# One unrolled block for embedding and attention, with the residual rows kept in SBUF

## What was changed

The blocks of embedding and attention become one, with no loop in it: all 22 tiles and 11 pairs are written out. The residual row is kept in SBUF, where it is no longer stored and loaded back, and GpSimd adds the output bias to it in place after the normalization has read it. Four buffers instead of eight hold the patches. The copy of a pair's tokens that the value projection read is gone; it reads them where they are. The two tiles of a pair share one gating step. The order of the work in a pair is a new one on TensorE, ScalarE and VectorE. For eight of the twelve heads VectorE still subtracts the row maximum before the exponential. For the last four, ScalarE takes the scores from PSUM and adds the negated, scaled maximum as its bias, head by head. The expert weights of the first layer are loaded during the attention, the 64-row half into the space of the embedding and the 128-row half into that of tokens and residual rows, and most of their splits are made there. GpSimd makes none of these splits any more.

The core of the diff, with declarations, semaphores and helpers that keep their work left out:

```diff
--- before.py
+++ after.py
-    resid_rows = nc.dram_tensor("resid", [NPAD, D], fp32).ap()
...
-        xparts = tokens[:, 0:4 * NPAD].rearrange("p (n t) -> p n t", n=4)
-        xp = tokens[:, :].bitcast(fp32r)[:, 0:4 * NPAD].rearrange("p (n t) -> p n t", n=4)
-        NX = 8
+        xparts = xpar[:, :].rearrange("p (i n t) -> p i n t", i=NIT, n=4)
+        xp = xpar[:, :].bitcast(fp32r).rearrange("p (i n t) -> p i n t", i=NIT, n=4)
+        res = [resid[0:TT, t * D:(t + 1) * D] for t in range(NT)]
+        w1a = w1as[:, 0:EF].rearrange("p (e f) -> p e f", e=E)
+        w1ah = w1as[:, :].bitcast(fp32r)[:, EF:2 * EF]
+        NX = 4
...
+                for n in range(NX - 1):
                     load_x(n)
+                sp.dma_start(wtop, w_qkv[0:P, :]).then_inc(ld_wtop, 16)
+                sp.dma_start(braw, b_qkv.rearrange("(p k) -> p k", p=96)).then_inc(ld_bqkv, 16)
+                load_x(NX - 1)
+                for r in range(2):
+                    sp.dma_start(wlow[r * D1:(r + 1) * D1, :], w_qkv[P:D, :]).then_inc(ld_wlow, 16)
+                for n in range(NX, NIT):
+                    sp.wait_ge(emb_done, 2 * (n - NX) + 2)
+                    load_x(n)
+                    if n == NX:
+                        sp.wait_ge(bhl_done, 1)
+                        for m in range(2):
+                            sp.dma_start(bqkv_split[m, :].rearrange("(p k) -> p k", p=96), bhl[:, m, :]).then_inc(bhl_w, 16)
...
+                sp.wait_ge(emb_done, NT)
+                sp.wait_ge(h_done, NT)
+                sp.wait_ge(res_done, NT)
+                sp.wait_ge(wbias, 1)
+                sp.wait_ge(const_dve, 1)
+                for r in range(2):
+                    sp.dma_start(w1b[r * D1:(r + 1) * D1, :, :], w1[P:D, :, :]).then_inc(ld_w1b, 16)
                 for t in range(NT):
...
-                        act.dma_start(resid_rows[t * TT:(t + 1) * TT, :], hbo[t % NR][:, :]).then_inc(resid_w[t % NR], 16)
...
+                def weights_low(m):
+                    pool.wait_ge(whi_done, m + 1)
+                    cols = slice(m % 3 * HD, (m % 3 + 1) * HD)
+                    if m < 3:
+                        pool.tensor_tensor(wp[:, WLO, cols], wtop[:, cols],
+                                           wpraw[:, WHI, cols], ALU.subtract).then_inc(wlo_done, 1)
+                    else:
+                        pool.tensor_tensor(wp[0:D1, WL1, cols], wlow[0:D1, cols],
+                                           wpraw[0:D1, WHH, cols], ALU.subtract).then_inc(wlo_done, 1)
+                def residual(t):
+                    pool.wait_ge(xn_done, t + 1)
+                    pool.tensor_tensor(res[t], res[t], bo, ALU.add).then_inc(res_done, 1)
+                def rstd_a(t):
+                    j = t % 2
+                    pool.wait_ge(mva_done, t + 1)
+                    pool.tensor_scalar(vea[j][:, :], mva[j][:, 1:2], EPS, None, ALU.add).then_inc(vea_done, 1)
+                    pool.wait_ge(vea_done, t + 1)
+                    pool.tensor_tensor(rsa[j][:, :], vea[j][:, :], mhalf[:, :], ALU.pow).then_inc(rsa_done, 1)
...
+                for t in range(NT):
+                    rstd_a(t)
+                    if t >= 1:
+                        residual(t - 1)
+                    if 4 <= t < 10:
+                        weights_low(t - 4)
+                residual(NT - 1)
+                rstd_b(0)
+                for i in range(NIT):
+                    rstd_b(2 * i + 1)
+                    row_copies(i)
+                    if i < LASTP:
+                        rstd_b(2 * i + 2)
+                    send_rows(i)
                 for p in range(2):
...
-                def probs(i, j):
-                    act.wait_ge(sub_done, i * 2 + (j + 2))
-                    nc.scalar.activation(pr[j][:, :, :], pr[j][:, :, :], ACT.Exp, scale=DH ** -0.5).then_inc(exp_done, 1)
...
+                def exp(t):
+                    j = t % 2
+                    act.wait_ge(nmx_done, t + 1)
+                    for n in range(HB):
+                        nc.scalar.activation(pr[j][:, 2 * HB + n, :], bank[4][0:TT, n * TT:(n + 1) * TT], ACT.Exp,
+                                             bias=nmx[j][:, n:n + 1], scale=DH ** -0.5)
+                    act.wait_ge(sub_done, t + 1)
+                    nc.scalar.activation(pr[j][:, 0:2 * HB, :], pr[j][:, 0:2 * HB, :], ACT.Exp, scale=DH ** -0.5).then_inc(exp_done, 1)
...
+                    nc.scalar.activation(el[:, :, :], dl[:, :, :], ACT.Exp).then_inc(el_done, 1)
                 def high_b(e):
+                    act.wait_ge(ld_w1b, 32)
                     nc.scalar.copy(w1bh[:, e * F:(e + 1) * F], w1b[:, e, :]).then_inc(hib_done, 1)
+                def high_a(e, tiles, residuals=0):
+                    act.wait_ge(ld_w1a, 16)
+                    act.wait_ge(v_full, 2 * tiles)
+                    if residuals:
+                        act.wait_ge(h2_done, residuals)
                     nc.scalar.copy(w1ah[:, e * F:(e + 1) * F], w1a[:, e, :]).then_inc(hia_done, 1)
...
+                for t in range(NT):
+                    tokens_high(t)
+                    if 2 <= t < 8:
+                        weights_high(t - 2)
+                act.wait_ge(bhl_in, 16)
+                nc.scalar.copy(wp[D1:D1 + 2, WL1, :], wlow[D1:D1 + 2, :]).then_inc(wbias, 1)
+                for c in range(HC):
+                    qk_evac(0, c)
+                v_evac(0)
+                exp(0)
+                for i in range(NIT):
+                    t0, t1 = 2 * i, 2 * i + 1
+                    more = i < LASTP
+                    if more:
+                        qk_evac(i + 1, 0)
+                    pt_evac(t0, 0)
+                    pt_evac(t0, 1)
+                    if more:
+                        qk_evac(i + 1, 1)
+                    exp(t1)
+                    if not more:
+                        v_evac(t1)
+                    pt_evac(t0, 2)
+                    if more:
+                        qk_evac(i + 1, 2)
+                        qk_evac(i + 1, 3)
+                        qk_evac(i + 1, 4)
+                    if i >= 1:
+                        x2_evac(i - 1)
+                    if more:
+                        qk_evac(i + 1, 5)
+                    zt_evac(t0, 0)
+                    zt_evac(t0, 1)
+                    if i >= 1:
+                        gate_exp(i - 1)
+                    if 1 <= i <= 8:
+                        high_b(i - 1)
+                    if more:
+                        v_evac(t1)
+                    else:
                         act.dma_start(w2s[:, :, :, :], w2[:, :, :, :]).then_inc(ld_w2, 16)
+                        high_a(3, NT)
+                    pt_evac(t1, 0)
+                    pt_evac(t1, 1)
+                    if more:
+                        exp(t1 + 1)
+                    pt_evac(t1, 2)
+                    if more:
+                        v_evac(t1 + 1)
+                    zt_evac(t1, 0)
+                    zt_evac(t1, 1)
+                    if i == 8:
+                        high_a(0, 16)
+                        high_a(5, 16, 6)
+                        high_a(6, 16, 10)
+                    if i == 9:
+                        high_a(7, 16, 14)
+                        high_a(1, 18)
+                        high_a(2, 20)
+                high_a(4, NT, 2)
+                x2_evac(LASTP)
+                gate_exp(LASTP)
...
+                def embed_out(t):
+                    j = t % 2
+                    dve.wait_ge(emb_done, t + 1)
+                    nc.vector.tensor_tensor(res[t], bank[4 + j][0:TT, 0:D], rowb, ALU.add).then_inc(h_done, 1)
+                    dve.wait_ge(h_done, t + 1)
+                    link(nc.vector.bn_stats(sta[j][:, :], res[t]))
+                    nc.vector.bn_aggr(mva[j][:, :], sta[j][:, :]).then_inc(mva_done, 1)
+                def embed_norm(t):
+                    j = t % 2
+                    dve.wait_ge(rsa_done, t + 1)
+                    dve.wait_ge(mva_done, t + 1)
+                    if t >= 2:
+                        dve.wait_ge(lt_done, t - 1)
+                    nc.vector.tensor_scalar(xn[j][:, :], res[t], mva[j][:, 0:1], rsa[j][:, 0:1],
+                                            ALU.subtract, ALU.mult).then_inc(xn_done, 1)
...
-                def sub_max(i, j):
-                    dve.wait_ge(scored, i * 2 + (j + 1))
+                def sub_max(t):
+                    j = t % 2
+                    dve.wait_ge(scored, t + 1)
                     for g in range(NG):
                         sv = bank[2 + g][0:TT, 0:HB * TT].rearrange("q (h k) -> q h k", h=HB)
                         last = nc.vector.reduce_max(mx[j][:, g * HB:(g + 1) * HB], sv, AX.X)
+                    link(last)
+                    nc.vector.tensor_scalar(nmx[j][:, :], mx[j][:, 2 * HB:H], -DH ** -0.5, None, ALU.mult).then_inc(nmx_done, 1)
+                    for g in range(2):
```

(229 more changed lines are left out.)

999 lines of the change are left out of this document (312 added, 687 removed).

## The program it belongs to

```python
h = patches @ tok_W.T + tok_b                    # patches 768 wide, h 192 wide
h = concatenate([cls_tok, h], axis=1)            # (64, 37, 192)

n = layernorm(h)
q, k, v = n @ W_Q + b_Q, n @ W_K + b_K, n @ W_V + b_V        # 12 heads of 64
s = where(causal, q @ k.T / sqrt(64), -1e5)
h = h + softmax(s) @ v @ W_O + b_O

n = layernorm(h)
probs = softmax(n @ gate_w + gate_b)             # 8 experts
topk_probs, topk_idx = top_k(probs, 2); topk_probs /= sum(topk_probs)
y_e = gelu(n @ w1[e] + b1[e]) @ w2[e] + b2[e]    # 192 -> 768 -> 192
h = h + sum of topk_probs * y_e over the two experts
```

## The kernel as it stood

| | |
|---|---|
| time, median of three runs | 631.47 us |
| time of the profiled execution | 632.06 us |
| its span | 630.1 us |
| TensorE busy | 547.9 us (87%) |
| VectorE busy | 386.0 us (61%) |
| ScalarE busy | 240.3 us (38%) |
| GpSimd busy | 227.4 us (36%) |
| mean granted TensorE clock | 0.936 |

### One profiled run, no edit

One profiled execution on the slowest core, in us unless ns is written; L12 is line 12 of the kernel. 1 busy time (PEld: TensorE's weight loads), 2 busy tenths in 40 slices (PEclk: granted clock), 3 DMA queues, 4 the chain that ended last, 5 costly groups with the idle time before them and its releaser, 6 DMA issues. The chain is left out here.

```text
span 630.1 us, 14618 instructions
## 1 busy us (share of the span) xinstructions
PE 547.9 (87%) x4334; PEld 519.1 (82%) x4335; DVE 386.0 (61%) x1240; ACT 240.3 (38%) x575; POOL 227.4 (36%) x304
## 2 busy tenths in 40 slices
PE   5547968999999999999999971089999999999992
PEld 5547956998999989999999861079999999999992
DVE  2326735497787877977868788644555545455540
ACT  1221233453654635536536382023333333333330
POOL 5258620015244153252441536303232333323232
PEclk9859979999999999999999976569999999999997
DMA  9951139201011010110110360203223232332321
GB/s 324 269 209 34 40 123 282 46 12 45 6 40 31 13 44 15 29 43 3 43 31 16 79 281 23 72 20 46 43 44 44 41 46 39 45 43 44 44 32 19
DMA packets 31284, 42.56 MB, mean 68 GB/s; under 512 B 7854, under 2 KB 28054, under 8 KB 30614
## 3 DMA queue, kind: packets, MB, share of 16 engines
q1 hardware_dynamic: 16062, 27.14, 14.9%
q0 software_dynamic: 11968, 8.09, 9.6%
q10 hardware_dynamic: 3228, 6.99, 3.1%
HBM read 29.37 MB, written 12.75 MB: 67 GB/s over the span
## 5 line engine op out<-in xcount | busy, mean ns | idle before, releaser
L1168 POOL DMA_INDIRECT out<-yout,idx x44 | 67.8, 1542 | 152.7 <-issue 98.2
L1316 PE MATMUL bank<-w2s,hidt 128*128 x528 | 93.1, 326 | 0.8 <-ACT hidt L1190 0.8
L556 POOL DMA_INDIRECT queue<-xr,sli x44 | 63.7, 1448 | 80.7 <-issue 80.4
L942 PE MATMUL bank<-tokens,wp 128*128 (+3 forms) x660 | 87.7, 286 | 3.6 <-ACTq L681 3.6
L1316 PEld LDWEIGHTS bank<-w2s,hidt 128*128 128x128 f32 x528 | 87.6, 190 | 1.0 <-issue 1.0
L942 PEld LDWEIGHTS bank<-tokens,wp 128*128 128x128 f32 (+1 forms) x660 | 79.9, 196 | 5.2 <-issue 3.8
L1248 DVE TENSOR_TENSOR ysum<-bank,b2s 128x192 f32<-128x192 f32 x44 | 15.7, 358 | 97.2 <-PE bank L1316 97.2
L1183 ACT ACTIVATE hid<-bank 128x384 f32<-128x384 f32 x88 | 38.4, 488 | 66.1 <-PE bank L1298 66.1
L365 PE MATMUL bank<-w1s 128*111 128x192 f32 x264 | 52.9, 358 | 6.7 <-DMA w1s<-in_xt 6.7
L365 PEld LDWEIGHTS bank<-w1s 128*111 128x111 f32 x264 | 48.1, 198 | 6.8 <-issue 6.4
L608 ACT COPY qk<-bank 128x444 f32<-128x444 f32 x66 | 34.9, 529 | 38.8 <-PE bank L942 38.8
(11 more groups left out here) (155 smaller groups left out, 1086.2 us busy)
## 6 DMA issues: line engine op xcount, KB each, us to landing
w1s<-in_xt SPq DMA_DIRECT2D x11, 666.0 KB, 14.5
w2s<-in_w ACTq DMA_DIRECT2D x1, 4608.0 KB, 15.0
xq<-queue SPq DMA_DIRECT2D x44, 97.0 KB, 1.9
w1s<-in_w SPq DMA_DIRECT2D x1, 3072.0 KB, 11.8
w1s<-in_w SPq DMA_DIRECT2D x2, 1536.0 KB, 20.8
resid<-hbo ACTq DMA_DIRECT2D x22, 83.2 KB
hb<-resid SPq DMA_DIRECT2D x21, 83.2 KB
out<-h SPq DMA_DIRECT2D x21, 83.2 KB
```

The lines of the kernel that those rows point to most:

```text
L556: nc.gpsimd.indirect_dma_start(out=queue[:, :], out_offset=bass.IndirectOffsetOnAxis(sli[p][j][0:rows, k:k + 1], 0), in_=xr[p][j][k][0:row ...
L942: last = mm(o, *(pair[::-1] if x_stationary else pair), start=(n == 0), stop=(n == len(steps) - 1))
L1168: nc.gpsimd.indirect_dma_start(out=acc[:, :], out_offset=bass.IndirectOffsetOnAxis(idx[u][:, :], 0), in_=yout[u][:, :], in_offset=None, bo ...
L1316: last = mm(bank[7][:, 0:D], hidt[:, k, :], w2_f[:, bass.ds(e * (KH * D) + k * D, D)], start=(k == 0), stop=(k == KH - 1))
```

## On the chip

Change in run time: +1.6%.

The changed kernel takes 642.91 us (median of four runs, 640.55 to 643.18), the kernel before 632.12 us: a ratio of 1.0164, 95% interval 1.0133 to 1.0195. The profiled execution has a span of 641.1 us, before 630.1. It is slower by 11 us where some 28 us less were forecast, and outside the range.

A forecast was written before the change was run, and what follows sets the result against it. TensorE was taken to bound the attention, with gains only at the two ends: 631.5 - 13 (embedding) - 5 (block boundary) - 12 (end of attention) = 601.5 us, put at 603 for the rstd wait, range 590 to 618.

The forecast's parts named there:

- The store of the residual rows: Embedding: with the rows kept in SBUF, the waits behind GpSimd's residual store go, minus 13 us.
- side risk worth 1.5 us: Embedding: the rstd wait inside every VectorE tile turn may lose some gain again; 603 said instead of 601.5 us.
- The block boundary: From 80 to 90 us, TensorE's gap at late bias, block boundary and token copy: minus 5 of 6.3 us.
- The attention: About 96 to 345 us: TensorE is busy throughout, so nothing counted, but for perhaps 2 us of stalls either way.
- strongest counter-case of the forecast: Attention: ScalarE's new order stalls TensorE some 3.5 us in each of 11 pairs, about 640 us; slower given 0.04.
- The end of the attention: From 370 us: about eight of VectorE's thirteen weight splits move into the attention, minus 10, and 2 for clock: minus 12.

## Afterwards

### Why the prediction was wrong

603 us were forecast, 28.5 less than before, and 642.9 were measured, 11 more.

**The main cause: the bias rows make the first addition 15.7 us late.** The forecast looked only at what the change takes away and put what it moves at nothing. The two loads of 111 bias rows of 768 bytes went from SyncE's queue, behind the first patches, to ScalarE's queue, a move that the description of the change does not name. The changed kernel issues them by 2 us, but VectorE could not make its first addition until 26.6 us (10.9 us before), and from 10 to 20 us VectorE, ScalarE and GpSimd did nothing at all. With these two loads alone put back the kernel took 626.0 us, not 642.9, which is 0.9912 of the kernel before: without this one move the change is faster.

It is neither the queue nor the shape alone, but the two together. With the loads left on ScalarE's queue but cut into 96 and 15 rows the kernel took 626.9 us and made its first addition at 11.9 us; in 111 rows on SyncE's queue they were in time as well. In the changed kernel ScalarE's queue moved 63 rows in 5 us, 12.6 a us, beside 384 packets (1.90 MB) of SyncE's, of which 339 were large and 45 had under 512 bytes; in the new shape it moved 252 packets in the same time.

The Trainium skill offers an explanation for both halves. By "DMA: Bandwidth & Descriptors", section "Why a DMA increments its semaphore by 16 and not by 1", a DMA runs on the largest number of engines up to 16 that divides the slowest dimension of both of its sides: 111 rows would lie on 3 of the 16, 96 on 16 and 15 on 15. By the section "Queues, rings and completion order", each engine takes turns between the queues, a packet of several descriptors at a time. An estimate from that page's 3 engines: 12.6 rows a us are one per 0.24 us and engine, and the 339 large packets on 16 full engines took 5 x 16 / 339 = 0.24 us each, so that one small row passes for each large packet. The rates of the trace agree with this, and the cut into 96 and 15 rows shows that on this queue the shape decides. The engine of each packet was not read, so that the rows lay on 3 engines, and the taking of turns, are not shown.

**The store of the residual rows: right, but half of it was taken back.** The forecast said that 13 us of waits behind the stores of residual rows would go. They went: none is left in the trace. But from the first to the last addition of the 22 tiles it took 61.4 us after 69.2, only 7.8 less. The forecast named the reason as a side risk worth 1.5 us: VectorE now normalizes a tile in the same turn in which it sums it up, and so waits for GpSimd's rstd 22 times, 15.7 us in all. With the normalization one turn later, and the bias rows on SyncE's queue, the additions took 52.1 us and the kernel 615.7 us, 10.3 less than with the bias rows alone. So the step was mis-sized: with the turn's order as before the additions gain 17.1 us (69.2 less 52.1), and the new order takes 9.5 of them back (61.6 less 52.1), not 1.5. No run puts the store back alone, so how much of the 17.1 us is its own is not shown.

**The block boundary: 5 us forecast, 0.6 measured.** From the last addition to the first projection it takes 6.6 us, before 7.2. The forecast put the gap down to the late bias, the boundary and the token copy. The boundary and the copy went, and the gap stayed. What is left is the chain of the last tile and behind it ScalarE's copy of the late bias, 2.11 us on two partitions in both kernels, for which TensorE's weight loads wait 3.2 us in the changed one; the granted clock is 0.50 from 90 to 100 us. No run takes this copy away, so its share is not shown.

**The attention: right in the sum, not quite in the reason.** TensorE was held to be the limit there, with nothing to gain. From the first projection to the last score it took 270.1 us before and 269.4 after. But with GpSimd's rstd put ahead of its sends of rows the changed kernel took 265.2 us there, so some 4 us of the 269.4 were stalls behind GpSimd's order. The exponentials are no cause either way: with them as before the kernel took 642.75 us against 642.91. The strongest counter-case of the forecast, that the new order of ScalarE stalls TensorE in each pair, did not happen. The time did end on the other side, by a cause that the forecast did not name; that its figure for this case, about 640 us, lies near the measured one is luck.

**The end of the attention: a gain of 12 us forecast, 4.7 lost.** The forecast counted eight of the thirteen splits of weights that VectorE makes at the end as leaving it. The eight of the 64-row half did leave, but the three that GpSimd had made came over to VectorE, and from the last score on VectorE still makes eight in the changed kernel. From the last score to the first queued rows it takes 57.0 us, before 52.3. The forecast read VectorE's busy time as its path and did not look at the order on GpSimd. There, one gating step for both tiles of a pair makes four sends of rows in a row, and the rstd of the next tile stands behind them. GpSimd in the last pair of the changed kernel (start, us, engine, line, what, idle before it):

```profile
365.57 2.94 POOL L365 DMA_INDIRECT queue<-xr,sli  x1 [4.95 <-issue]
368.82 1.38 POOL L365 DMA_INDIRECT queue<-xr,sli  x1 [0.30 <-issue]
370.50 1.36 POOL L365 DMA_INDIRECT queue<-xr,sli  x1 [0.30 <-issue]
372.17 1.36 POOL L365 DMA_INDIRECT queue<-xr,sli  x1 [0.30 <-issue]
373.56 0.24 POOL L346 TENSOR_SCALAR veb<-mvb 111x1 f32<-111x1 f32 x1
373.89 0.57 POOL L348 TENSOR_TENSOR rsb<-veb,mhalf 111x1 f32<-111x1 f32 x1
```

VectorE at the same time, with the three splits ahead of the row maxima, and then waiting for that rstd:

```profile
364.46 2.69 DVE L688 TENSOR_TENSOR w1as<-w1as 128x768 fp32r<-128x768 f32 x3
367.07 1.67 DVE L602 TENSOR_REDUCE mx<-bank 111x4 f32<-111x444 f32 x3
...
370.68 0.18 DVE L630 BATCH_NORM_AGGREGATE mvb<-stb 111x2 f32<-111x6 f32 x1
...
374.56 0.38 DVE L638 TENSOR_SCALAR xr<-h,mvb,rsb 111x192 f32<-111x192 f32 x1 [1.76 <-POOL rsb L348]
```

and TensorE, which has no projections of a next pair to fill with:

```profile
368.80 0.55 PE L879 MATMUL bank<-ident,pr 111*111 111x111 f32 x4
374.99 0.45 PE L912 MATMUL bank<-ident,xr 111*128 111x111 f32 x1 [5.64 <-DVE xr L638]
```

The statistics are ready at 370.9 us and GpSimd takes them up at 373.6, behind four sends of 1.4 to 2.9 us. In the kernel before only two sends stood ahead of that rstd: its statistics were ready at 374.7 us and it started at 375.9. TensorE stands for 5.6 us and then runs at a granted clock of 0.50, its lower level, 1.2 GHz:

```profile
370.00:375.00 5.00, 0.01 (x1) 0.01 (x1) 3.00 (x7) 2.14 (x5) 3.74 (x6) 0.84 0.28 64
375.00:380.00 5.00, 4.33 (x32) 3.90 (x34) 2.78 (x12) 0.58 (x2) 1.89 (x2) 0.50 0.04 15
380.00:385.00 5.00, 4.46 (x23) 4.09 (x22) 0.00 (x0) 2.87 (x6) 0.00 (x0) 0.50 0.68 236
```

The very last tile meets the same order once more: its statistics are ready at 393.2 us, and its rstd starts behind four sends at 398.2. With the rstd ahead of the sends, and the three splits moved behind the routing, the kernel took 637.3 us instead of 642.9. From the last score to the last sum of values it took 20.5 us instead of 25.3, and TensorE's wait of 5.6 us became one of 1.9. How the gain in the last pair divides between the sends and the splits was not tried apart. Even so the end from the last score to the queue takes 54.9 us, more than the 52.3 before; that the joint gating of two tiles, with all four of its last sends after the second tile, accounts for the rest fits the traces, but no run shows it alone.

### What to carry to other kernels

Cost what a change moves, not only what it removes: here two small loads that went to another queue decided the sign of a large change, since the block that they open could add nothing without them. Ask of each small load on the opening path how many rows it has and what large transfer it runs beside. Here 111 rows were late only in another queue beside the large loads: back in the same queue, right behind the first patches, or cut into 96 and 15 rows, they cost nothing (626.0 and 626.9 us). And where one engine serves two chains in program order, a short step that another engine waits for (an rstd of 0.8 us) belongs ahead of long issues (four sends, 8.0 us in the last pair) and a turn away from its user.

### What the runs showed of the hardware that was not expected

- Two loads of 111 rows of 768 bytes, 166 KB together, were issued on ScalarE's queue by 2.1 us and were waited for until 26.6 us beside loads of 576 to 1152 KB on SyncE's. Cut into 96 and 15 rows they were in when the first sum came, at 11.9 us, and so they were in 111 rows in SyncE's own queue, at 10.9 us.
- After TensorE had stood for 5.6 us at 370 us, its granted clock was 0.50 for the next 10 us, though it was busy 4.33 and 4.46 of 5 us in them: the stall cost more than its own length.
- An indirect send of rows occupied GpSimd for 1.36 to 2.94 us, and the four in the last pair ended 8.0 us after the first began (365.57 to 373.53).
